# Single rows fetched by SyncE and ScalarE at byte addresses in three layers of a graph network

**Trace summary.** How to read it: one execution, slowest core, us unless ns; L and a number is a source line. 1 busy time by engine, 2 the same in 40 slices (tenths; PEclk the granted TensorE clock), 3 DMA queues, 4 the chain that set the end, 5 groups by cost and what they waited for, 6 DMA issues and landing times. The chain is left out here.

```text
span 17557.6 us, 96705 instructions
## 1 busy us (share of the span) xinstructions
PE 2445.3 (14%) x11904; PEld 1984.3 (11%) x11904; DVE 5638.6 (32%) x13768; ACT 2838.2 (16%) x4017; POOL 8075.9 (46%) x8433
## 2 busy tenths in 40 slices
PE   3223330020000000000000000455554200000000
PEld 2122220010000000000000000344443200000000
DVE  9987882021111111200000001455554311111112
ACT  1454551000101001011111111111111200000001
POOL 0444555454434343543434445565665443444433
PEclk8555555555555555555555555777777555555555
DMA  4000000011111111110111101222222111111111
GB/s 149 14 10 10 9 10 17 10 43 32 34 28 35 31 31 29 34 33 26 34 31 28 32 27 34 64 70 68 70 70 57 23 30 32 29 33 28 34 27 37
DMA packets 718416, 634.02 MB, mean 36 GB/s; under 512 B 484652, under 2 KB 542149, under 8 KB 716735
## 3 DMA queue, kind: packets, MB, share of 16 engines
q0 software_dynamic: 269440, 237.51, 7.2%
q1 hardware_dynamic: 399068, 225.05, 4.5%
q10 hardware_dynamic: 49248, 165.27, 2.4%
HBM read 322.32 MB, written 304.83 MB: 36 GB/s over the span
## 5 line engine op out<-in xcount | busy, mean ns | idle before, releaser
L1281 POOL DMA_INDIRECT l_rows<-table,l_sources x4623 | 4377.1, 947 | 5656.1 <-ACT banks L1662 1432.4
L669 POOL DMA_INDIRECT e_rows<-in_rec,base x1472 | 1466.1, 996 | 1967.3 <-DMA rec_s<-e_rows 999.7
L1281 POOL DMA_INDIRECT l_pair<-table,l_slab x1568 | 1490.3, 950 | 1000.0 <-ACT l_turned L1699 525.4
L1505 DVE TENSOR_TENSOR_SCAN l_totals<-l_factor,banks 128x510 f32<-128x510 f32 (+3 forms) x672 | 752.6, 1161 | 3183.9 <-ACT banks L1662 3139.8
L1436 DVE TENSOR_TENSOR l_score<-l_rows,base 128x14 f32<-128x14 f32 x224 | 38.5, 172 | 5211.5 <-DMA l_rows<-table 5170.4
L1672 ACT COPY l_kept<-l_totals 128x476 f32<-128x476 f32 (+3 forms) x672 | 637.7, 966 | 5735.4 <-DVE l_totals L1505 5364.5
L1622 PE MATMUL banks<-ident,l_kept 128*65 128x128 f32 (+2 forms) x4 | 1.8, 462 | 10232.8 <-DVE junk L1554 10232.8
L1622 PEld LDWEIGHTS banks<-ident,l_kept 128*65 128x65 f32 (+2 forms) x4 | 0.7, 171 | 10234.8 <-DVE junk L1554 10234.8
L393 DVE COPY_PREDICATED area<-banks,area 128x2048 f32<-128x2048 int32 x342 | 869.2, 2596 | 0.2
L1612 PE MATMUL banks<-w_each,l_turned 128*128 128x288 f32 (+1 forms) x1344 | 690.0, 604 | 1117.6 <-ACT l_turned L1699 636.6
L822 PE MATMUL banks<-marks 125*128 125x98 bf16 x3200 | 636.6, 365 | 1381.4 <-DVE marks L804 908.2
(11 more groups left out here) (314 smaller groups left out, 6080.8 us busy)
## 6 DMA issues: line engine op xcount, KB each, us to landing
l_rows<-table SPq DMA_DIRECT2D x6784, 0.3 KB
l_rows<-table,l_sources POOLq DMA_INDIRECT x4623
late_rows<-in_rec SPq DMA_DIRECT2D x4096, 0.1 KB
l_rows<-table SPq DMA_DIRECT2D x3584, 0.2 KB
sums<-l_kept ACTq DMA_DIRECT2D x112, 476.0 KB
sums<-l_kept SPq DMA_DIRECT2D x224, 231.0 KB
sums<-l_kept ACTq DMA_DIRECT2D x112, 462.0 KB
seeds<-late_rows SPq DMA_DIRECT2D x130, 392.0 KB
```

Of the source, the lines that this page charges most:

```text
L669: GP.indirect_dma_start(e_rows[:, u, g, :], None, A["rec16"], bass.IndirectOffsetOnAxis(e_ids[:, s * G16 + g:s * G16 + g + 1], 0)).then_in ...
L1281: GP.indirect_dma_start(pair[:, u, g, 0:D] if gated else rows[:, u, g, :], None, table[l], bass.IndirectOffsetOnAxis(at, 0)).then_inc(rows ...
L1505: V.tensor_tensor_scan(flat(totals[:, s % 2, h, 0:n, :]), flat(factor[:, s % 2, 0:n, :]), flat(fresh[s % 2][h][:, 0:n, :]), 0.0, ALU.mult, ...
```

**Starting point.**

| what | before |
|---|---|
| median of 3 runs | 17533.1 us |
| profiled execution, its time | 17559.35 us |
| profiled execution, span | 17557.6 us |
| GpSimd (POOL) busy | 8075.9 us (46%) |
| VectorE (DVE) busy | 5638.6 us (32%) |
| ScalarE (ACT) busy | 2838.2 us (16%) |
| row gathers by GpSimd in layers 1, 2 and 4 (L1281) | 4623, mean 947 ns, 0.30 us between two |
| single rows by SyncE in layers 1, 2 and 4 (L1348) | 6784 + 3584 |
| single attribute rows by SyncE (L633) | 4096 |

**Reference program.**

```python
def _L1_gnn_ref(x, edge_index):          # layer 2
    msgs = x[src]
    out = jax.ops.segment_sum(msgs, dst, num_segments=x.shape[0])

def _L3_gnn_ref(h, src, dst, W, b):      # layer 4
    x = jnp.concatenate([h[src], h[dst]], axis=-1)
    e = jax.nn.leaky_relu(x @ W.T + b)
    e_max = jax.ops.segment_max(e, dst, num_segments=n)
    e_exp = jnp.exp(e - e_max[dst])
    e_sum = jax.ops.segment_sum(e_exp, dst, num_segments=n)
    alpha = e_exp / e_sum[dst]
    out = jax.ops.segment_sum(h[src] * alpha, dst, num_segments=n)

x = _layernorm(x + _L0_gnn_ref(...))     # layer 1
x = _layernorm(x + _L1_gnn_ref(x, edge_index))
x = _layernorm(x + _L2_gnn_ref(...))     # layer 3
x = _layernorm(x + _L3_gnn_ref(...))
```

**Patch.** A column in 46 is fetched by SyncE and a column in 56 by ScalarE, in quarters of 32 rows, in place of one in 56 by SyncE. The node numbers of these columns are multiplied once by the bytes of a row, and each DMA takes its row from a flat view of bytes. ScalarE fetches a quarter a step, six steps ahead. In layer 2 VectorE makes the copies into PSUM that ScalarE made. GpSimd's gathers of attributes no longer wait for steps of the histogram.

```diff
-        ALONE_FIRST = {0: 3, 1: 0, 3: 0}
-        alone_at = lambda l, s: l in ALONE_FIRST and s % 4 == 3 and s // 4 >= ALONE_FIRST[l]
+        SP_STRIDE, SP_FIRST = {0: 46, 1: 46, 3: 46}, {0: 2, 1: 0, 3: 0}
+        ACT_STRIDE, ACT_EVERY, ACT_FIRST, ACT_LEAD = 56, {0: 1, 1: 1, 3: 1}, {0: 2, 1: 1, 3: 1}, {0: 6, 1: 6, 3: 6}
+        QUARTERS = [(0, 32), (32, 32), (64, 32), (96, 32)]
...
+        def fetch_row(eng, l, to, at, landed):
+
+            flat = byte_view(table[l].rearrange("n w -> (n w)"))
+            eng.dma_start(byte_view(to), flat[bass.ds(at, 4 * TWL[l])].rearrange("(o w) -> o w", o=1)).then_inc(landed, 16)
...
-                        for h in range(P // ALONE_EACH):
-                            q = s // 4 * (P // ALONE_EACH) + h
-                            _, at = nc.values_load_multi_w_load_instructions(
-                                alone_ids[q:q + 1, :], [mybir.EngineType.SP], min_val=0, max_val=NODES - 1,
-                                skip_runtime_bounds_check_because="source nodes of real and padded places are under NODES")
-                            for i in range(ALONE_EACH):
-                                p = h * ALONE_EACH + i
-                                sp.dma_start(rows[p:p + 1, u, G - 1, :], table[l][bass.ds(at[i], 1), :]
-                                             ).then_inc(alone_in[s // 4 % 2], 16)
+                        for t, c in by_sp.items():
+                            if c // G == s:
+                                if l == 0 and t == SP_FIRST[l]:
+                                    sp.wait_ge(alone_scaled, 3)
+                                if s >= RING:
+                                    sp.wait_ge(*done(read_last, s - RING))
+                                for a, n in QUARTERS:
+                                    fetch_part(t, a, n)
...
+                    def fetch_alone(s, r, u):
+
+                        for t, c in by_act.items():
+                            h = s - (c // G - ACT_LEAD[l])
+                            if 0 <= h < len(ACT_PARTS[l]):
+                                if l == 0 and t == ACT_FIRST[l] and h == 0:
+                                    act.wait_ge(alone_scaled, 3)
+                                if h == 0 and c // G >= RING:
+                                    act.wait_ge(*done(read_last, c // G - RING))
+                                a, n = ACT_PARTS[l][h]
+                                at = row_places(l, mybir.EngineType.Activation, ACT_AT + t, a, n)
+                                for i in range(n):
+                                    fetch_row(act, l, rows[a + i:a + i + 1, c // G % RING, c % G, :], at[i],
+                                              act_rows_in.of(act_no[t]))
...
-                        in_turn(STEPS, RING, [(1, keep), (1, save), (0, scan_weight)] if soft else
-                                [(0, take_rows), (1, keep), (1, save)])
+                        in_turn(STEPS, RING, [(1, keep), (1, save), (0, scan_weight), (0, fetch_alone)] if soft else
+                                [(0, spread_same), (1, keep), (1, save), (0, fetch_alone)])
...
-                        order = [(0, total(0)), (0, total(1)), (0, carry_on(0)), (0, carry_on(1))]
+                        order = [(0, take_rows(0)), (0, take_rows(1)), (0, total(0)), (0, total(1)), (0, carry_on(0)),
+                                 (0, carry_on(1))]
...
-                paced = BEGUN + s * (2 * HSTEPS - BEGUN) // ESTEPS - PACED_BACK
-                if paced >= BEGUN:
-                    pool.wait_ge(*hist["ds"[paced // HSTEPS]]["hot"].done(paced % HSTEPS))
```

More of the change, by code:

```diff
@@ L49, in later, with __init__, numbers, of @@
     return s >= k if isinstance(s, int) else True
+class Turns:
+    def __init__(self, sems, k):
+        self.sems, self.k, self.n = sems, k, 0
+    def numbers(self, n):
+        self.n += n
+        return range(self.n - n, self.n)
+    def of(self, i):
+        return self.sems[i % len(self.sems)]
+    def done(self, i):
+        return self.of(i), (i // len(self.sems) + 1) * self.k
 class Stage:
@@ L178, in build @@
         late_ids = sbt(top, "late_ids", [P, 64], I32)
-        ALONE_EACH = 32
-        alone_ids = sbt(top, "alone_ids", [P, ALONE_EACH], I32)
+        alone_wide = sbt(top, "alone_wide", [P, P], I32)
+        alone_slim = sbt(top, "alone_slim", [P, P], I32)
         late_rows = sbt(top, "late_rows", [P, 64, RE])
@@ L591, in build @@
         ESTEPS = ATTRS_AT // G16
-        PACED_BACK = 8
         late_ids_in, late_in, late_saved = sem("late_ids_in"), sem("late_in"), sem("late_saved")
@@ L605, in save_late @@
             sp.dma_start(rec_s.rearrange("(p c) w -> p c w", p=P)[:, W - LATE:, :], late_rows[:]).then_inc(late_saved, 16)
-            sp.wait_ge(late_saved, 16)
+            sp.wait_ge(late_saved, 32)
         taking = ExitStack()
@@ L612, in build @@
         attr_rows = late_rows[:, 0:ATTRS, :]
-        attr_ids_in, attr_scaled, attr_saved = sem("attr_ids_in"), sem("attr_scaled"), sem("attr_saved")
+        alone_ids_in, alone_scaled = sem("alone_ids_in"), sem("alone_scaled")
         THIRD = -(-P // 3)
@@ L618, in scale_attr_ids @@
         def scale_attr_ids(dve):
-            dve.wait_ge(attr_ids_in, 16)
-            V.tensor_scalar(attr_ids[:], attr_ids[:], 4.0 * RE, None, ALU.mult).then_inc(attr_scaled, 1)
+            dve.wait_ge(alone_ids_in, 16)
+            V.tensor_scalar(attr_ids[:], attr_ids[:], 4.0 * RE, None, ALU.mult).then_inc(alone_scaled, 1)
         def take_attrs(sp, n):
@@ L627, in take_attrs @@
                 if p == 0:
-                    sp.wait_ge(attr_scaled, 1)
+                    sp.wait_ge(alone_scaled, 1)
                 _, at = nc.values_load_multi_w_load_instructions(
@@ L642, in save_attrs @@
             sp.dma_start(rec_s.rearrange("(p c) w -> p c w", p=P)[:, ATTRS_AT:ATTRS_AT + ATTRS, :],
-                         attr_rows).then_inc(attr_saved, 16)
+                         attr_rows).then_inc(late_saved, 16)
         E_SAVE = 4
@@ L677, in take_sync @@
             sp.dma_start(e_ids, ids).then_inc(e_ids_in, 16)
-            sp.dma_start(attr_ids[:], ids[:, ATTRS_AT:ATTRS_AT + ATTRS]).then_inc(attr_ids_in, 16)
+            sp.dma_start(attr_ids[:], ids[:, ATTRS_AT:ATTRS_AT + ATTRS]).then_inc(alone_ids_in, 16)
             sp.dma_start(late_ids[:], ids[:, W - LATE:]).then_inc(late_ids_in, 16)
@@ L692, in take_sync @@
             in_turn(ESAVES, 2, [(0, save)])
-            sp.wait_ge(attr_saved, 16)
+            sp.wait_ge(late_saved, 16)
             for h in range(2):
@@ L1172, in build, with row_places, load_places @@
         sources_in = sem("sources_in")
-        ALONE_FIRST = {0: 3, 1: 0, 3: 0}
-        alone_at = lambda l, s: l in ALONE_FIRST and s % 4 == 3 and s // 4 >= ALONE_FIRST[l]
-        alone_ids_in = sem("alone_ids_in")
+        SP_STRIDE, SP_FIRST = {0: 46, 1: 46, 3: 46}, {0: 2, 1: 0, 3: 0}
+        ACT_STRIDE, ACT_EVERY, ACT_FIRST, ACT_LEAD = 56, {0: 1, 1: 1, 3: 1}, {0: 2, 1: 1, 3: 1}, {0: 6, 1: 6, 3: 6}
+        QUARTERS = [(0, 32), (32, 32), (64, 32), (96, 32)]
+        ACT_PARTS = {0: QUARTERS, 1: QUARTERS, 3: QUARTERS}
+        ACT_AT = P // 2
+        alone_at_byte = [alone_wide, alone_slim, alone_slim, alone_wide]
+        byte_view = lambda a: a.bitcast(mybir.dt.uint8)
+        sp_rows_in = Turns([sem(f"sp_rows_in{i}") for i in range(7)], 16 * P)
+        act_rows_in = Turns([sem(f"act_rows_in{i}") for i in range(5)], 16 * P)
+        def fetch_row(eng, l, to, at, landed):
+            flat = byte_view(table[l].rearrange("n w -> (n w)"))
+            eng.dma_start(byte_view(to), flat[bass.ds(at, 4 * TWL[l])].rearrange("(o w) -> o w", o=1)).then_inc(landed, 16)
+        def row_places(l, engine, q, a, n):
+            _, at = nc.values_load_multi_w_load_instructions(
+                alone_at_byte[l][q:q + 1, a:a + n], [engine], min_val=0,
+                max_val=(NODES - 1) * 4 * TWL[l],
+                skip_runtime_bounds_check_because="source nodes of real and padded places are under NODES")
+            return at
+        def load_places(sp, q, n, words):
+            with nc.allow_non_contiguous_dma(reason="single words of a few columns, once"):
+                sp.dma_start(alone_slim[q:q + n, :], words).then_inc(alone_ids_in, 16)
         def edge_layer(l, k, kind, got, extra=None, first_do={}, node_stage=None):
@@ L1232, in edge_layer, with wait_alone @@
                 steps_in = lambda u: range(u, STEPS, RING)
-                cols_by_pool = lambda s: G - alone_at(l, s)
+                by_sp = {t: SP_STRIDE[l] * (t + 1) - 1 for t in range(SP_FIRST[l], W // SP_STRIDE[l])} if l in SP_FIRST else {}
+                by_act = {t: ACT_STRIDE * (t + 1) - 2 for t in range(ACT_FIRST[l], W // ACT_STRIDE, ACT_EVERY[l])} if l in ACT_FIRST else {}
+                alone = set(by_sp.values()) | set(by_act.values())
+                cols_by_pool = lambda s: G - sum(c // G == s for c in alone)
```

(68 more changed lines are left out.)

**Predicted.** Layers 1, 2 and 4 were taken as bound by issuing single rows, not GpSimd's gathers. Rounds of 88 to 95 us gave 220 to 470 us a layer, taken as about 250, 750 in three: 16750 us, range 15600 to 17650.

**Effect.** The edit saved 5.5% of the run time.

The changed kernel takes 16595.82 us (median of 8 runs, 16563.14 to 16618.88), the kernel before in the same comparison 17557.6 us (8 runs); the ratio is 0.9454, with a 95% interval of 0.9443 to 0.9465. The profiled span falls from 17557.6 to 16584.9 us.

What follows compares the result with a forecast made beforehand.

Steps and rivals of the forecast that it cites:

- the issuing of single rows: Layers 1, 2 and 4: said to bind, not GpSimd's gathers; GpSimd needs only 69 us of a 123.6 us round.
- the better rate: Single rows addressed by bytes: 0.32 us each with GpSimd idle, 96 in 63.87 us overall, read from attribute rows.
- taking 33 columns a layer from GpSimd: Layers 1, 2 and 4: moving these columns to the other engines alone was said to be worth little.
- the 88 to 95 us: Round of 46 columns: GpSimd busy 55 us, then 33 to 40 us for the other rows; 1.9 to 2.07 us a column.
- The mis-sized term: Rest of a 46-column round, GpSimd idle: 80 to 100 rows at 0.34 us plus word loads, 33 to 40 us.
- 32 issues ahead of its scan factors: ScalarE, every step: a quarter's row issues come before its scan factors, so the poorer end was taken.
- the poorer end: Gain per layer: about 250 us taken out of 220 to 470, 750 us in three layers.
- VectorE's two copies: Layer 2: copies of about 1 us each, said to fit beside the forecast gain.
- The unpaced attributes: Attribute stage: unpaced gathers said to bring nothing, since the stage goes at the pace of SyncE's 96 rows a save.
- the 220 to 470: Gain in us a layer, from 1.9 to 2.07 us a column against 2.21.
- The way to the other side: Issuers slow one another, 233 rows share one rate: round 115 us, layers grow 450 us, about 18850 us; chance of slower 0.23.

**Why the prediction came out right in time and wrong in part.**

The forecast was 16750 us (15600 to 17650), the measured time 16595.82 us against 17557.6.

**What binds the kernel.** The forecast had the issuing of single rows as the limit of layers 1, 2 and 4 and not GpSimd's gathers. That is right, and more so than it said: with no single rows at all, every column gathered by GpSimd, it takes 13931.55 us against 17701.07 (0.7871), and layer 4 takes 2189.7 us against 3475.2.

**The main cause of the gain** is the form of the address. With single rows in the old columns only, all by SyncE but addressed by bytes, the kernel takes 0.9370 of before (0.9355 to 0.9386), which is all of the gain (0.9454 with the whole change). With the changed kernel's columns addressed by node number it takes 1.0313. An address by bytes saves the FUSED_REGOPS ahead of each DMA: two instructions a row and not three. That is worth 0.1 us a row beside an idle GpSimd (0.48 to about 0.36). Beside a gathering one an instruction starts only every 1.4 us in the trace, and the row goes from 4.1 to 2.7 us. In one round of 56 columns of layer 4 some 10 more rows went out beside the gathers, and the 89 to 100 others cost 0.48 in place of 0.55 us each; by these counts the two bring about 6 us of the round each. The forecast took the better rate from the attribute rows, which were addressed by bytes already; it did not see that the price is counted in instructions, though the trace of before shows it.

**The further columns** bring nothing in sum: 0.9370 with the old columns, 0.9454 with all of the change. That they lose 0.8 points is not shown, since the kernel before differed as much between the two measurements. By layers, the further columns go with 34.7 and 50.2 us less in layers 1 and 4 and with 125.8 us more in layer 2, of which the last alone is far beyond such a difference; in both kernels VectorE copied in layer 2, and no run had the old columns with ScalarE copying. The forecast said that taking 33 columns a layer from GpSimd is worth little. It lacked two effects:
- SyncE's column in 46 in place of 56 costs 4.6 points (hundredths of the time before) by itself (0.9835 with these columns and none by ScalarE). In layer 4 a round of 46 columns takes 99.7 us then, outside the 88 to 95 us that the forecast gave to SyncE's rows alone. The mis-sized term is the stretch in which GpSimd stands still: 33 to 40 us were forecast, with rows at 0.34 us, and GpSimd's 31 stops take 1315.4 us, 42.4 each.
- ScalarE's columns bring back 3.8 points. The forecast counted it against them that each step carries 32 issues ahead of its scan factors and took the poorer end for it. The trace shows those waits (VectorE stands 1345.8 us for ScalarE in layer 4), but they split GpSimd's gathers: 80 stops in layer 4 and not 31, and most runs are of 12 to 14 or of 26 to 28 gathers. Waits that made GpSimd gather in runs of 27 and 28 in place of 55, added to the kernel with the old columns by bytes, took it from 0.9370 to 0.8692 of before. So shorter runs of gathers are worth much; that ScalarE's columns gain by just this is inferred from the number of stops, since no run gave those stops without its rows in the same columns.

**Layer 2.** The forecast said that VectorE's two copies of about 1 us fit beside the rest. That step failed: with the copies back in ScalarE layer 2 takes 2958.8 us and not 3271.6, and the kernel 0.9277 of before. This is why layer 2 gained 221.9 us where layer 4 gained 395.3. Their length alone does not give it: all 224 copies take 192.5 us of VectorE, which in this layer stands for 1819.6 us ahead of its scans. With ScalarE copying GpSimd stops 101 times in the layer and not 50 times, which fits the worth of shorter runs, but no run isolated it.

**The unpaced attributes** were to bring nothing. The stage before layer 1 ends 14.6 us earlier (3560.6 against 3575.2 us), 0.1% of the time. In the six other kernels, whose attributes are unpaced too, it ends between 3578.0 and 3644.5 us, so these 14.6 us are no gain that is shown.

**The size.** 250 us a layer were forecast, 958 us in three were measured, 222 to 395 a layer and so within the 220 to 470 that the sum gave before the poorer end was taken. In part that is luck. The 88 to 95 us for a round of 46 columns come true (90.6 us in layer 4) only since ScalarE's columns, which the forecast took for a cost, make up for SyncE's rows, which cost more than it said (99.7 us alone).

**The way to the other side.** The forecast's case against itself was that SyncE and ScalarE slow one another and share one rate. They don't: beside GpSimd's gathers SyncE issues a row every 2.7 us while ScalarE issues one every 2.6 us (SyncE six rows in 16.1 us, ScalarE four in 10.5 us), and with ScalarE issuing none SyncE needs the same 2.7 us (eleven in 30.1 us).

The Trainium skill says in "DMA: Bandwidth & Descriptors", section "Issuing engines are not separate DMA queues", that starting DMAs on several engines at once saves only the sequencer's time to start them, which is usually small beside the DMA. In this case the time to start them is what counts: in 40 us of the kernel before with GpSimd gathering, SyncE's queue took 0.1% of the 16 DMA engines and GpSimd's 13.2%.

```profile
q0 software_dynamic: 977, 1.02, 13.2%
q1 hardware_dynamic: 18, 0.00, 0.1%
```

**What to carry to other kernels.**

Where an engine issues many small DMAs while GpSimd gathers, count the instructions ahead of each DMA, not the bytes: beside the gathers every register operation cost as much as the issue. Before columns are taken from a slow gatherer, run it without helpers; here 128 single rows cost more than the gather they replaced, and the kernel was faster with none. A late engine that seems only to add waits can help by splitting another's long runs, so look at the number of stops as well as at their sum.

**What the runs showed of the hardware that was not expected.**

- While GpSimd issues indirect DMAs every 1.25 us, an instruction of SyncE's or ScalarE's queue takes 700 ns and starts 1.4 us after the one before: a register move (29 ns otherwise), the register operation ahead of a DMA addressed by node number (37 ns) and the issue of a DMA (225 ns) alike. SyncE and ScalarE are slowed to this at the same time, each for itself. No run shows what they wait for. A shortage of DMA bandwidth is unlikely by the shares above. The instruction queue had no packet in the 40 us of the kernel before, so a slow fetch of instructions isn't seen there either.
- The slowing sets in late and ends late. In one round of layer 4 of the kernel before GpSimd sets out at 14528.25 us, and SyncE still issues 17 rows from 14527.35 to 14539.50 us before it falls to one in 4 us. GpSimd's last gather ends at 14596.6 us, and SyncE's instructions come 1.4 us apart until 14602.5 us. In the kernel with added waits SyncE issued 31 rows in the first 12 us of a run of gathers and 10 in the 22 us after them. Shorter runs of gathers have more of their time in this first stretch.
- GpSimd alone, with no single rows, gathers a column in 1.39 us over long stretches, not in the 1.25 us of its bursts. In 100 us of layer 4, 72 gathers were busy for 73.9 us, 1.03 us each in place of 0.95; the rest is between them (0.36 us in place of 0.30). Why both are longer was not isolated.
